# A selective scan with one product and one scan instruction for each state, its step sizes on GpSimd, and attention values projected as whole tiles

### What does this kernel compute?

```python
# layers 0, 1, 2: q, k, v = projections of the normalised tokens (12 heads)
V = jnp.einsum('btc,hcd->bthd', x, W_V) + b_V      # layer 1; Q and K are then rotated (rope)
# layer 3, once for each direction
xz = x @ in_w.T;  xc, z = jnp.split(xz, 2, axis=-1)          # 384 channels each
u  = jax.nn.silu(conv_b + sum(conv_w[:, k] * xpad[:, k:k + L, :] for k in range(4)))
proj = u @ xproj_w.T
dtx, Bm, Cm = jnp.split(proj, [dt_rank, dt_rank + n], axis=-1)   # 12, 16, 16
dt = jax.nn.softplus(dtx @ dt_w.T + dt_b)
dA = jnp.exp(dt[..., None] * A)
dBu = dt[..., None] * Bm[:, :, None, :] * u[..., None]
h = dA_t * h + dBu_t;  y = jnp.einsum('bdn,bn->bd', h, C_t)      # over t, 16 states n
y = (y + u * Dp) * jax.nn.silu(z);  out = y @ out_w.T
mo = (out_f + out_b) @ bm_out_w.T + bm_out_b;  layernorm(mo + x) * ln_g + ln_b
```

### What does the change do?

In layers 0 and 2 the values of one tile (128 tokens, both halves of the heads) come from whole-tile matmuls, and VectorE copies each tile out in four pieces of 64 partitions. Layer 1 has a function of its own: the values are made between the items of Q and K, ScalarE copies them out, and GpSimd adds the bias. In the scan, one product (128x1536) and one scan (128x1536) serve a state; the order of chunks in PSUM alternates with the state's parity. The step sizes and `du` move from VectorE to GpSimd; the split of B's rows moves to GpSimd and ScalarE. `dA` has six buffers instead of four, and the rows of C two instead of four. The pieces of the next block are placed at other states. Two tensors of the last projection are loaded when its phase begins. The diff, cut to its core:

```diff
+                        for n in four:
+                            t = tiles[n - nT]
+                            nc.tensor.matmul(ps[n % 8][:, 0:2 * cols], R.top[:, t * P:(t + 1) * P], wv[:, 0],
+                                             start=True, stop=False)
+                        for n in beside(four, block_of):
+                            t = tiles[n - nT]
+                            last = nc.tensor.matmul(ps[n % 8][:, 0:2 * cols], rest_of(R, t // 4, t % 4 * P, t % 4 * P + P),
+                                                    wv[side(t // 4), 1], start=False, stop=True)
                     last.then_inc(s.mm, 4)
...
+            @block.vector
+            def _(dve):
+                if bt is not None:
+                    dve.wait_ge(weights.wv_loaded, have)
+                for n, t in enumerate(tiles):
+                    dve.wait_ge(s.mm, nT + n + 1)
+                    for b in range(2):
+                        for e in range(2):
+                            dst = V[64 * e:64 * e + 64, t, b]
+                            src = ps[(nT + n) % 8][64 * b:64 * b + 64, e * cols:(e + 1) * cols]
+                            if bt is None:
+                                last = nc.vector.tensor_copy(dst, src)
+                            else:
+                                last = nc.vector.tensor_tensor(dst, src, bv[64 * b:64 * b + 64, e * cols:(e + 1) * cols], ALU.add)
+                    last.then_inc(s.v, 1)
...
+def project_rotated(nc, R, tag, weights, outs, V, pairs):
+    cols = V.shape[3]
+    items = [(pair, b) for pair in pairs for b in range(NB)]
+    units = [(8 * a + 4 * c + j, e) for a in range(2) for j in range(4) for c in range(2) for e in range(2)]
+    ROUNDS = len(units) // 4
+    EACH = len(items) // ROUNDS
...
+            @block.tensor
+            def _(pe):
+                def heads(n):
+                    (pair, b) = items[n]
+                    if n >= 2:
+                        pe.wait_ge(s.made, 4 * (n - 1))
+                    for k, g in enumerate(pair):
+                        out = pq[(2 * n + k) % 4][:]
+                        nc.tensor.matmul(out, w[:, 0, g * P:(g + 1) * P], R.top[:, b * BLK:(b + 1) * BLK],
+                                         start=True, stop=False)
+                        last = nc.tensor.matmul(out, w[side(b), 1, g * P:(g + 1) * P], rest_of(R, b), start=False, stop=True)
+                    last.then_inc(s.mm, 1)
+                def values(first):
+                    four = range(first, first + 4)
+                    if first >= 4:
+                        pe.wait_ge(s.v, first)
+                    for n in four:
+                        t, e = units[n]
+                        nc.tensor.matmul(pv[n % 4][:, 0:cols], R.top[:, t * P:(t + 1) * P], wv[:, 0, e * cols:(e + 1) * cols],
+                                         start=True, stop=False)
+                    for n in beside(four, lambda n: units[n][0] // 4):
+                        t, e = units[n]
+                        last = nc.tensor.matmul(pv[n % 4][:, 0:cols], rest_of(R, t // 4, t % 4 * P, t % 4 * P + P),
+                                                wv[side(t // 4), 1, e * cols:(e + 1) * cols], start=False, stop=True)
+                    last.then_inc(s.mv, 4)
+                pe.wait_ge(weights.w_loaded, 32)
+                heads(0)
+                heads(1)
+                pe.wait_ge(weights.wv_loaded, 48)
+                for k in range(ROUNDS):
+                    values(4 * k)
+                    for n in range(EACH * k + 2, min(EACH * k + EACH + 2, len(items))):
+                        heads(n)
+            @block.scalar
+            def _(act):
+                for n, (t, e) in enumerate(units):
+                    act.wait_ge(s.mv, n + 1)
+                    for b in range(2):
+                        last = nc.scalar.activation(V[64 * e:64 * e + 64, t, b], pv[n % 4][64 * b:64 * b + 64, 0:cols], ACT.Copy)
+                    last.then_inc(s.v, 1)
+            @block.gpsimd
+            def _(pool):
+                def add_bias(k):
+                    pool.wait_ge(s.v, 4 * k + 4)
+                    for t in sorted({t for t, e in units[4 * k:4 * k + 4]}):
+                        nc.gpsimd.tensor_tensor(V[:, t], V[:, t], bv[:].unsqueeze(1).broadcast_to([P, 2, cols]),
+                                                ALU.add).then_inc(s.vb, 1)
+                pool.wait_ge(weights.wv_loaded, 48)
+                for n, (pair, b) in enumerate(items):
+                    rows = slice(b * BLK, (b + 1) * BLK)
+                    pool.wait_ge(s.made, 4 * n + 2)
+                    nc.gpsimd.tensor_tensor(outs[pair[0]][:, rows], product(n, 0), product(n, 1),
+                                            ALU.subtract).then_inc(s.turned, 1)
+                    pool.wait_ge(s.made, 4 * n + 4)
+                    nc.gpsimd.tensor_tensor(outs[pair[1]][:, rows], product(n, 2), product(n, 3),
+                                            ALU.add).then_inc(s.turned, 1)
+                    if n % EACH == EACH - 1:
+                        add_bias(n // EACH)
...
-PE_X, PE_DT = 10, 12
-PE_D = (9, 11, 15)
-ACT_Z = 12
-ACT_IN, ACT_CONV, ACT_SILU, ACT_X, ACT_DT, ACT_LN = 1, 7, 9, 11, 13, 15
-DVE_SPLIT, DVE_DT = 11, 15
+PE_IN, PE_CONV, PE_X, PE_DT, PE_Z = 0, 3, 7, 9, 12
+PE_D = (6, 8, 15)
+ACT_IN, ACT_CONV, ACT_SILU, ACT_X, ACT_DT, ACT_LN, ACT_Z = 1, 4, 6, 8, 10, 12, 13
+ACT_CUT = 11
+POOL_FIRST, POOL_LAST, POOL_STEP = 8, 11, 12
+Uses = namedtuple("Uses", "x z conv row dt")
+FIRST, LATER = Uses(0, 3, 6, 9, 10), Uses(0, 10, 3, 6, 7)
...
-        du = m.sb("du", [P, DC, BLK])
-        ln = R.top[:, 5 * BLK:5 * BLK + DC * BLK].rearrange("p (c n) -> p c n", c=DC)
+        du = m.sb("du", [P, 2, DC, BLK])
+        ln = m.sb("ln", [P, DC, BLK])
         RD = 6
-        RA = 4
-        RC = 4
+        RA = 6
+        RC = 2
...
-        bc = [m.ps(f"w{k}", [P, 512]) for k in range(2)]
-        xx = [m.ps(f"x{k}", [P, 512]) for k in range(2)]
+        four = m.ps("wx", [P, 4, 512])
+        bc = [four[:, 0], four[:, 3]]
+        xx = [four[:, 1], four[:, 2]]
...
+        def term(n):
+            return four[:, 1:4] if n % 2 else four[:, 0:3]
+        def last_over_rows(ap, n):
+            return ap if n % 2 else ap[:, ::-1]
+        def state_of(ring, n):
+            return run(ring[:, n % 2 * DC:n % 2 * DC + DC])
+        def run(ap):
+            return ap.rearrange("p c n -> p (c n)")
...
+                def first_rest(j, b):
+                    pool.wait_ge(s.pj, j + 1)
+                    nc.gpsimd.tensor_tensor(rest[0:3 * BC], rest[0:3 * BC], parts[:, b], ALU.subtract).then_inc(s.r1, 1)
+                def last_part(j, b):
+                    pool.wait_ge(s.v, j + 1)
+                    nc.gpsimd.tensor_tensor(parts[2 * BC:3 * BC, b], rest[2 * BC:3 * BC], mid[2 * BC:3 * BC],
+                                            ALU.subtract).then_inc(s.bcp, 1)
+                    pool.wait_ge(s.bcp, j + 1)
+                def step_size(j, b, c):
+                    pool.wait_ge(s.ln, j + 1)
+                    nc.gpsimd.tensor_tensor(dts[:, b, c], dts[:, b, c], ln[:, c], ALU.add).then_inc(s.dt, 1)
+                def step_u(j, b, c):
+                    pool.wait_ge(s.dt, j * DC + (c + 1))
+                    nc.gpsimd.tensor_tensor(du[:, b, c], dts[:, b, c], us[:, b, c], ALU.mult).then_inc(s.du, 1)
...
+                        if not last_block and n == POOL_FIRST:
+                            first_rest(i + 1, 1 - b)
+                        elif not last_block and n == POOL_LAST:
+                            pool.wait_ge(s.hc, i * ST + (n + 1 + RC) * DC)
+                            last_part(i + 1, 1 - b)
+                        elif not last_block and n == POOL_STEP:
+                            step_size(i + 1, 1 - b, 0)
+                            step_size(i + 1, 1 - b, 1)
+                        elif not last_block and n == POOL_STEP + 1:
+                            step_size(i + 1, 1 - b, 2)
+                            step_u(i + 1, 1 - b, 0)
+                        elif not last_block and n == POOL_STEP + 2:
+                            step_u(i + 1, 1 - b, 1)
+                            step_u(i + 1, 1 - b, 2)
...
+                    nc.scalar.activation(rest[:], early[0:dtr.stop, :], ACT.Copy)
                     nc.scalar.activation(rows32[:], early[0:BC, :], ACT.Copy)
                     nc.scalar.activation(parts[:, b], early[0:3 * BC, :], ACT.Copy).then_inc(s.pj, 1)
-                def store_dt(j, b, c, bank=early):
-                    act.wait_ge(s.full, j * USES + (DTS + c + 1))
-                    nc.scalar.activation(dts[:, b, c], bank[:], ACT.Identity, bias=db[:, c:c + 1]).then_inc(s.free, 1)
-                    act.wait_ge(s.free, j * USES + (DTS + c + 2))
-                    nc.scalar.activation(ln[:, c], dts[:, b, c], ACT.Abs).then_inc(s.A, 1)
-                    act.wait_ge(s.A, j * 2 * DC + (2 * c + 3))
```

(108 more changed lines are left out.)

128 lines of the change are left out of this document (55 added, 73 removed).

### Where does the old version spend its time?

The page is one execution under the profiler, slowest core; times in us unless marked ns, Lnnn a source line. Parts: engine busy times, 40 slices in busy tenths (PEclk is TensorE's granted clock), DMA queues, the critical chain, the costliest instruction groups (busy, mean ns, idle before and its releaser), DMA issues. The chain is left out here.

```text
span 3124.4 us, 63571 instructions
## 1 busy us (share of the span) xinstructions
PE 2582.2 (83%) x24406; PEld 1799.2 (58%) x24406; DVE 1749.3 (56%) x3336; ACT 1067.8 (34%) x1779; POOL 1213.7 (39%) x1004
## 2 busy tenths in 40 slices
PE   4776599798779599977899989778898888966598
PEld 4456599733665489945799967323333333323597
DVE  5453300183824722217777731359999999997222
ACT  2333144300622011122333332256665566632122
POOL 3012155370213023303566610036666666663154
PEclk9997699898989599988999998888999999998699
DMA  5100366600001146510000030111111111110365
GB/s 132 34 7 2 100 165 162 158 1 11 3 14 47 40 124 153 124 36 8 3 5 4 5 97 1 29 38 41 45 48 44 45 44 43 46 44 0 103 158 128
DMA packets 87584, 179.08 MB, mean 57 GB/s; under 512 B 15446, under 2 KB 51338, under 8 KB 83850
## 3 DMA queue, kind: packets, MB, share of 16 engines
q1 hardware_dynamic: 65850, 153.84, 18.0%
q0 software_dynamic: 21504, 22.03, 3.8%
HBM read 154.06 MB, written 23.35 MB: 57 GB/s over the span
## 5 line engine op out<-in xcount | busy, mean ns | idle before, releaser
L2359 POOL TENSOR_TENSOR ms_H<-ms_H,ms_Cs 128x512 f32<-128x512 f32 x384 | 487.5, 1298 | 312.8 <-DVE ms_H L2569 312.8
L2436 PE MATMUL ms_y<-ms_H,ident 128*128 128x512 f32 x768 | 416.6, 659 | 121.8 <-POOL ms_H L2359 69.7
L2436 PEld LDWEIGHTS ms_y<-ms_H,ident 128*128 128x128 f32 x768 | 141.8, 203 | 379.3 <-POOL ms_H L2359 279.0
L2504 ACT ACTIVATE xnT<-ms_dt,m3x_A 128x504 f32<-128x504 f32 x384 | 267.0, 712 | 201.1 <-DVE ms_H L2569 197.0
L2569 DVE TENSOR_TENSOR_SCAN ms_H<-xnT,ms_x 128x512 f32<-128x512 f32 x256 | 296.9, 1200 | 6.4 <-ACT xnT L2504 6.1
L1206 POOL TENSOR_TENSOR nw_T<-nw_N,nw_i 128x384 f32<-128x384 f32 x192 | 188.4, 1013 | 101.3 <-DVE nw_N L1320 94.8
L2563 DVE TENSOR_TENSOR ms_x<-ms_w,ms_du 128x512 f32<-128x512 f32 x256 | 163.8, 685 | 17.2 <-PE ms_w L2398 14.3
L1463 PE MATMUL f1e_u<-f1e_xT,f1e_wu 96*128 96x256 f32 x768 | 171.0, 383 | 0.9 <-ACT f1e_xT L1489 0.9
L1463 PEld LDWEIGHTS f1e_u<-f1e_xT,f1e_wu 96*128 96x128 f32 x768 | 147.2, 192 | 21.1 <-issue 1.3
L1279 ACT ACTIVATE nw_Q<-nw_p 128x384 f32<-128x384 f32 x192 | 94.2, 491 | 187.2 <-PE nw_p L1225 187.2
L2569 DVE TENSOR_TENSOR_SCAN ms_H<-xnT,ms_w 128x512 f32<-128x512 f32 x128 | 152.6, 1192 | 0.0
(11 more groups left out here) (516 smaller groups left out, 4922.6 us busy)
## 6 DMA issues: line engine op xcount, KB each, us to landing
ms_Cs<-ms_C SPq DMA_DIRECT2D x128, 256.0 KB, 3.3
f1e_wu<-in_f_up SPq DMA_DIRECT2D x16, 1152.0 KB, 7.7
f0e_wu<-in_f_up SPq DMA_DIRECT2D x24, 576.0 KB
f0e_wd<-in_f_down SPq DMA_DIRECT2D x24, 576.0 KB
f3e_wu<-in_f_up SPq DMA_DIRECT2D x16, 768.0 KB, 5.5
f1e_wd<-in_f_down SPq DMA_DIRECT2D x16, 576.0 KB, 8.7
tok_xt<-in_x SPq DMA_DIRECT2D x16, 480.0 KB, 4.2
f3e_wd<-in_f_down SPq DMA_DIRECT2D x16, 384.0 KB, 6.0
```

The costliest lines, as they stand in the source:

```text
L2359: nc.gpsimd.tensor_tensor(H[:, q % RD], H[:, q % RD], Cs[:, n % RC], ALU.mult).then_inc(s.hc, 1)
L2436: nc.tensor.matmul(py[c][:], R.ident[:], H[:, (n * DC + c) % RD], start=(n == 0), stop=(n == NS - 1)).then_inc(s.yy, 1)
L2504: nc.scalar.activation(seqs(dA[:, q % RA])[:, :, 1:], seqs(dts[:, b, c])[:, :, 1:], ACT.Exp, scale=A[:, c, n:n + 1]).then_inc(s.ea, 1)
```

### What were the times without the change?

| what | value |
|---|---|
| time, median of 3 runs | 3124.51 us |
| profiled execution: time, span | 3126.46 us, 3124.4 us |
| busy over the span: PE, DVE, ACT, POOL | 2582.2, 1749.3, 1067.8, 1213.7 us |
| scan stage, identity matmuls first to last | 2072.9 to 2822.2 us |
| in 2300 to 2500 us: busy PE, DVE, ACT, POOL | 173.47, 192.40, 117.52, 128.79 us |
| the same stretch: granted TensorE clock | 0.95 |
| in 2200 to 2600 us, one piece of work for a block on DVE: `du`, step size | 2.702, 2.045 us |
| layer 1 projections, first matmul to last value copy | 628.2 to 763.0 us |
| layer 0 projections, first matmul to last value copy | 117.5 to 188.1 us |
| values alone, first matmul to last copy: layer 1, layer 0 | 694.9 to 763.0, 150.8 to 188.1 us |

### Did it help?

Run time went up by 0.68%.

The kernel after takes 3147.84 us (median of 7 runs, 3138.91 to 3153.98) against 3124.54 us before (7 runs); the ratio is 1.0068, with a 95% interval of 1.0051 to 1.0084. It is slower by 0.7%, where 72 us less had been forecast.

| stage | before, us | after, us | difference |
|---|---|---|---|
| layer 0 projections (117.5 to 188.65; 116.8 to 178.4) | 71.1 | 61.6 | -9.5 |
| layer 1 projections (628.2 to 763.6; 619.2 to 762.2) | 135.4 | 143.0 | +7.6 |
| layer 2 projections (1358.6 to 1413.6; 1359.4 to 1412.6) | 55.0 | 53.2 | -1.8 |
| scan, first scan to last identity matmul (2070.2 to 2822.2; 2068.6 to 2846.5) | 752.0 | 777.9 | +25.9 |
| last projection, first addition of the directions to first residual addition | 20.2 | 14.9 | -5.4 |

What follows compares the result with a forecast made beforehand. The relay over GpSimd and TensorE, busy TensorE and new GpSimd work bound the scan; GpSimd and TensorE bound layer 1. Gains of 14 + 35 + 25 less 2 made 72 us, so 3052 us, range 3012 to 3092.

Steps and rivals of the forecast that it cites:

- One product and one scan: Scan: one product and one scan over 1536 columns take 5.1 us a state, against 5.4 to 5.5 us.
- The three chunks would reach GpSimd together: Scan: 5.2 to 5.3 us from scan end to the product two states on helps hold a block at about 92 us.
- The work taken from VectorE: Scan: the split, `du` and step sizes, which add about 8 us a block on VectorE, leave that engine.
- Layer 1's projections: Layer 1: whole tiles halve TensorE's passes for the values; the stage takes 100 us instead of 135, 35 us gained.
- the scan's: Whole scan: a block goes from about 94 to about 92 us, giving 14 us, not 80.
- the other bound of the forecast: Layer 1: GpSimd's 48 rotations and 16 bias additions, 91 us, bound the stage along with TensorE.
- Layers 0 and 2: Projections: layer 0's values fall from 38 to about 25 us; with layer 2's same code, 25 us gained for the two.
- The late load: Last projection: loading late costs 2 us.
- A relay that stretches the states: Scan, slower side: the GpSimd and TensorE relay makes a state 6.5 us, a block 106, the kernel 3162; chance 0.04.
- the likeliest case: Scan: a block of about 92 us, within the forecast of 3052 us for the kernel.

### Why the prediction failed

The main cause of the measured outcome is the merged scan: one scan of 1536 columns for each state instead of three of 512. With the product in three pieces in both kernels, merging the scan alone raised the time from 3067.65 to 3151.03 us. With products and scans both in three again, and all else as in the change, the kernel took 3067.65 us, 57 us under before. The scan stage was 708.3 us long with separate scans and 785.2 us with the merged one. TensorE's granted clock over it was 0.99 and 0.94, and how much of the difference the clock makes no run shows; in the change the block told of below, 97.7 us long, ran at 0.97, against 88.9 us and 1.00 for a block in the middle of the scan with products and scans in three.

- **One product and one scan were to save the fixed part of two of three instructions, 5.4 to 5.5 us a state falling to 5.1.** This is the step that failed first. Instructions of VectorE that don't wait for the one just ahead already overlapped: an undisturbed state took 5.13 us before, with 0.59 us for a product and 1.12 for a scan of 512 columns from start to start, and the merged ones take three times that, 1.77 and 3.35 us. No time was saved, and as the scan now waits for the whole product and the next product for the whole scan, 0.19 us were added: 5.31 us a state. The busy sums of the groups had hidden it, as they count an overlap of two groups in both: 1.27, 0.69, 2.32 and 1.19 us, the durations of the groups in an undisturbed state, sum to 5.47 us, and their starts are 5.13 us apart. The Trainium skill (VectorE: DVE Perf Modes, section Two Vector instructions with no wait between them) has an instruction start ahead of the other's end unless it is held; the trace agrees, with starts 0.59 us apart for products that last 0.69. The same page's section Rules for kernel authors says "Minimize op *count*, not sems"; here a state of two instructions with a wait before each took 5.31 us and one of six without such waits 5.13, and the measurement decides.
- **The three chunks would reach GpSimd together, and the relay over GpSimd and TensorE to the next rows would hold a block at about 92 us.** The mechanism was right and its size too small: a block took 97.7 us. The way from the end of a scan to the product two states on had been put at 5.2 to 5.3 us, with 1.0 us for the last identity matmul; in a state with a convolution piece it took 7.26 us, as the identity matmuls of all three chunks stood behind 3.60 us of convolution in TensorE's order and took 2.57 us up to the rows. One block shows 5.05 us of waits for rows, 4.85 for decays from ScalarE and 1.97 for `du` from GpSimd. The middle term was missing from the forecast. ScalarE loads a table, runs both SiLUs and loads the table back (5.5 us), and only then makes the decays; a merged scan needs all three of them, a scan of one chunk needs one. The wait at that place was 3.51 us with the merged scan and 2.24 us with three scans, 1.27 us less, about what two more decays take (six took 3.75 us). With the rows spread ahead of the identity matmuls the waits for rows vanished, the wait at ScalarE's burst grew to 6.00 us, and the kernel took 3128.31 us, 20 less than the change. Over the whole scan stage, from three products and three scans to the change, VectorE's waits for rows rose from 9.4 to 36.7 us, for decays from 15.8 to 37.2, for `du` from 7.0 to 13.7. With up to 0.18 us a state of waits for itself, 23 us in 128 states, that makes up the 70 us by which the stage grew; the sum is somewhat larger, since a state held by another engine does not wait for VectorE as well.
- **The work taken from VectorE was worth about 8 us a block.** Most of it was paid: with three products and three scans the scan stage took 708.3 us against 752.0 before, 5.5 us a block. That kernel also had the new places of the pieces, six decay buffers instead of four and two rows of C instead of four; no run tells their shares apart. All this gained 44 us there, and merging lost 70.
- **Layer 1's projections were to fall from 135 to 100 us.** They took 143, and this term missed by 43 us, as much as the scan's (14 us of gain forecast, 25.9 lost). The values did halve on TensorE (68.8 to 35.3 us), but the forecast took the heads at their old 66 us. They had owed that to pairs of half-height passes, on the upper and the lower half of the partitions, that ran side by side, and to long runs of passes of one height. In the new order each item works on one block of tokens, and the passes for the remaining 64 features have no partner: the heads cost TensorE 107.9 us instead of 68.2. In the old projection, taking the pairing away, by another order of the token blocks, raised those passes from 23.8 to 44.4 us and the kernel by 20 us (3137.44 to 3157.19). The Trainium skill (TensorEngine Tiling, section Key Properties) says that a change of tiling mode drains TensorE; the traces agree so far as passes that alternate by twos take 1.05 us a pair and a run of eight 0.455 us each, but no run changed that alone. GpSimd, the other bound of the forecast, was busy 87.9 of 144 us, and VectorE's waits there, 73.6 us, all ended with TensorE.
- **Layers 0 and 2 were to give 25 us.** They gave 9.5 and 1.8. Layer 0's size was nearly right (four copies a tile at 0.356 us, 61.6 us for the stage where about 58 were expected). Layer 2 has values of half as many columns; its old values took 22 us, not 38, and there was little to gain.
- **The late load was to cost 2 us, a figure that came from no row.** The stage became 5.4 us shorter: GpSimd, held up by the load, started 3.9 us later than VectorE's additions, and they ran at 0.68 us each instead of 1.62. By the traces alone this is the load's doing; no run put it back.

The range, 3012 to 3092 us, missed the 3147.84 us by 56 us. The two steps to blame are the saving expected of merged instructions, with the unseen wait for ScalarE and the undersized way over TensorE behind it, and the heads of layer 1 taken at a price that belonged to their old order. A relay that stretches the states had been named as the way to the slower side, at 106 us a block and 4%; the block of 97.7 us lies between that and the likeliest case.

### What carries over to other kernels?

Read the cost of an instruction from start to start in an undisturbed stretch of the timeline: if neighbours overlap, as they did here, one of three times the length may save nothing, and it turns three early handovers into one late one, for which every engine that feeds or follows it then waits in lots. Where engines pass tiles in a ring, keep the handover small and spend the effort on moving work off the limiting engine. Before the order of a TensorE loop is changed, ask which of its passes run in pairs and how often their height changes, since the same matmuls in another order cost 107.9 instead of 68.2 us here.

### What did the runs show of the hardware?

- Twelve VectorE additions with both inputs in SBUF took 18.6 us when GpSimd started its additions with them, and 7.3 us when GpSimd started 3.9 us behind them (1.62 and 0.68 us each). In the second case the delay fell on GpSimd: its first addition took 5.07 us and ended 1.7 us after VectorE's last, where an addition of the same shape took 1.8 us undisturbed. The Trainium skill (SBUF — State Buffer, section Who interferes with whom) says that such an instruction contends with a GpSimd one that reads SBUF; the trace agrees. The 5.4 us gained in the last projection go back to this by the traces alone, as no run put the load back.
- A product or a scan with one input in PSUM and one in SBUF showed no such effect: the merged scans lasted 3.352 to 3.356 us, all 128 of them, with GpSimd at work beside them.
- A wait of VectorE for its own last instruction cost 0.09 to 0.12 us in the undisturbed states of the middle blocks, and up to 0.20 us in the last block of the change (product at 2819.82, lasting 1.77; scan at 2821.79).
